# A mixture-of-experts stage whose scaled results are stored with the expert as innermost index

## The chip, the cores and the metric

The kernel runs on all 8 cores of one Trainium2 chip. Every core runs the same program on its own padded copy of the sequence and writes its own 256 output tokens; the cores do not talk to each other. The metric is the device time of the slowest core, in microseconds (us), as the median of several executions.

## The reference, cut to what matters

Four blocks follow each other on a sequence of 2048 tokens of 128 channels, each as `x = x + block(layernorm(x))`: an oscillator recurrence, a top-1 mixture of experts, a causal attention, and six layers of windowed attention with feed-forward. The change lies in the second:

```
probs = softmax(x @ Wg + bg)                  # 128 "routes"
idx   = argmax(probs);  p = probs[idx];  e_idx = idx % 8
h     = relu(x @ We[e] + be[e])               # for all 8 experts, 128 columns each
out   = sum over e of onehot(e_idx)[e] * h[e] * p
```

All arithmetic here is fp32.

## The kernel before

The stage is the function `experts`. It treats the 2048 tokens as 16 tiles of 128 tokens (tokens on the partitions), and the tiles alternate between two sets of buffers (`p = t % 2`). The order on each engine is the order in which the code is written; engines meet only at semaphores.

TensorE (PE), for tile t: a router product (L507, its bias L508), then two products of 512 columns for the 8 experts (L514) with their biases (L515) into two banks of PSUM. From tile 2 on it waits for `experts_scaled` of tile t-2 before it overwrites those banks.

VectorE (DVE), for tile t: `max` (L530), negation (L535), `max_index` (L536), two small steps that make the expert's number (L538, L540), the reciprocal `top_p` (L543), which waits for ScalarE's Exp, and `select` (L549): a row of 8 numbers per token, p at the chosen expert and 0 at the others. Then, for the tile before (u = t-1): the sum over the experts (L554, a `tensor_reduce` from 128x1024 to 128x128), the addition to `x` (L557), and the statistics of tile u-1 for the next normalisation (L523).

ScalarE (ACT), for tile t: Exp with its accumulator (L570), which waits for `max_index` of the tile, and then, once `select` is there, eight ACTIVATEs (L578), one for each expert, which read 128 columns of PSUM, apply Relu with `select[e]` as the scale, and write `scaled_exp`.

`scaled_exp` is laid out `[P, 2, N_EXP, P]`: buffer, expert, column. ScalarE therefore writes 128 neighbouring fp32 numbers, and VectorE's sum reads, for each of the 128 columns, eight numbers that lie 512 bytes apart.

When all 16 tiles are done, `normalise_and_transpose` (L97 to L123) takes the statistics of all of them before it can start, and the causal attention follows.

Of the kernel before, what the change touches and what calls it, by code (L numbers as in the profile page):

```python
# [12 lines left out]
ACT = mybir.ActivationFunctionType  # L13
ALU = mybir.AluOpType
AX = mybir.AxisListType

CORES = 8
P = 128
# [451 lines left out]
def experts(nc, r, sem):  # L470

    hT, banks = r.hT, r.banks
    with nc.Block() as block:

        @block.gpsimd
        def _(pool):

            pool.dma_start(r.k_row_f[:, :], r.d['k_rows']).then_inc(sem.rows_loaded, 16)
            pool.dma_start(r.q_row_f[:, :], r.d['q_row']).then_inc(sem.rows_loaded, 16)
            pool.wait_ge(sem.rows_loaded, 32)  # L480
            pool.tensor_copy(r.k_row[:, :], r.k_row_f[:, :]).then_inc(sem.rows_cast, 1)
            pool.tensor_copy(r.q_row[:, :], r.q_row_f[:, :]).then_inc(sem.rows_cast, 1)

        @block.sync
        def _(sp):
            sp.wait_ge(sem.rows_cast, 2)
            for half in range(2):
                at = 64 * half + PAD_ROW
                sp.dma_start(r.k_all[at:at + 4, :, :], r.k_row[:, :].unsqueeze(1).to_broadcast([4, UNITS, T])
                             ).then_inc(sem.rows_placed, 16)  # L490
                sp.dma_start(r.q_all[at:at + 1, :, :], r.q_row[:, :].unsqueeze(1).to_broadcast([1, UNITS, WIN])
                             ).then_inc(sem.rows_placed, 16)
            load_layer(sp, r, sem, 0)
            at = r.const_at["base_tab"]
            sp.dma_start(r.base_tab[:, :, :].rearrange("p a n -> p (a n)"), r.d['constants'][:, at:at + 4 * WIN]).then_inc(sem.base_loaded, 16)
            sp.wait_ge(sem.rows_placed, 64)

        @block.tensor
        def _(pe):
            pe.wait_ge(sem.wB_loaded, 32)  # L500
            for t in range(TILES):
                tok = slice(t * P, (t + 1) * P)
                if t >= 2:

                    pe.wait_ge(sem.router_exp, t - 1)
                bank = banks[t % 2]
                pe.matmul(bank[:, 0:P], hT[:, tok], r.wgate[:, :], start=True, stop=False)  # L507
                pe.matmul(bank[:, 0:P], r.ones3b[:, :], bias(r, GATE_BIAS), start=False, stop=True).then_inc(sem.routed, 1)  # L508
                if t >= 2:

                    pe.wait_ge(sem.experts_scaled, t - 1)
                for h in range(2):
                    bank = banks[2 + 2 * (t % 2) + h]
                    pe.matmul(bank[:, :], hT[:, tok], r.wexp[:, 4 * h:4 * h + 4, :].rearrange("p e f -> p (e f)"), start=True, stop=False)  # L514
                    mm = pe.matmul(bank[:, :], r.ones3b[:, :], bias(r, EXPERTS_BIAS, h * BT, BT), start=False, stop=True)  # L515
                mm.then_inc(sem.experts_made, 1)

        @block.vector
        def _(dve):
            def take_statistics(t):  # L520

                dve.wait_ge(sem.moe_added, t + 1)
                dve.bn_stats(r.stats[:, t, :], r.x[:, t, :]).then_inc(sem.stats, 1)  # L523

            for t in range(TILES + 1):
                if t < TILES:
                    p = t % 2

                    dve.wait_ge(sem.routed, t + 1)
                    dve.max(r.top8[:, p, :], banks[p][:, 0:P]).then_inc(sem.top_found, 1)  # L530
                    dve.wait_ge(sem.top_found, t + 1)
                    if t >= 2:

                        dve.wait_ge(sem.router_exp, t - 1)
                    dve.tensor_scalar(r.top_neg[:, p, :], r.top8[:, p, 0:1], -1.0, None, ALU.mult).then_inc(sem.top_neg, 1)  # L535
                    dve.max_index(r.top_at[:, p, :], r.top8[:, p, :], banks[p][:, 0:P]).then_inc(sem.index_found, 1)  # L536
                    dve.wait_ge(sem.index_found, t + 1)
                    dve.tensor_scalar(r.expert_u[:, p, :], r.top_at[:, p, 0:1], r.N_EXP - 1, None, ALU.bitwise_and).then_inc(sem.expert_found, 1)  # L538
                    dve.wait_ge(sem.expert_found, t + 1)
                    dve.tensor_copy(r.expert_f[:, p, :], r.expert_u[:, p, :]).then_inc(sem.expert_cast, 1)  # L540

                    dve.wait_ge(sem.router_exp, t + 1)
                    dve.reciprocal(r.top_p[:, p, :], r.router_sum[:, p, :]).then_inc(sem.prob_ready, 1)  # L543
                    dve.wait_ge(sem.expert_cast, t + 1)
                    dve.wait_ge(sem.prob_ready, t + 1)
                    if t >= 2:

                        dve.wait_ge(sem.experts_scaled, t - 1)
                    dve.tensor_scalar(r.select[:, p, :], r.iota8[:, :], r.expert_f[:, p, :], r.top_p[:, p, :], ALU.is_equal, ALU.mult  # L549
                                      ).then_inc(sem.selected, 1)  # L550
                if t >= 1:
                    u = t - 1
                    dve.wait_ge(sem.experts_scaled, u + 1)
                    dve.tensor_reduce(r.moe[:, u % 2, :], r.scaled_exp[:, u % 2, :, :].rearrange("p e f -> p f e"), AX.X, ALU.add  # L554
                                      ).then_inc(sem.experts_summed, 1)
                    dve.wait_ge(sem.experts_summed, u + 1)
                    dve.tensor_tensor(r.x[:, u, :], r.x[:, u, :], r.moe[:, u % 2, :], ALU.add).then_inc(sem.moe_added, 1)  # L557
                    if u >= 1:
                        take_statistics(u - 1)
            take_statistics(TILES - 1)  # L560

        @block.scalar
        def _(act):
            for t in range(TILES):
                p = t % 2
                act.wait_ge(sem.index_found, t + 1)
                act.wait_ge(sem.top_neg, t + 1)
                if t >= 2:
                    act.wait_ge(sem.prob_ready, t - 1)
                act.activation(r.junk[:, :], banks[p][:, 0:P], ACT.Exp, bias=r.top_neg[:, p, :], accum_out=r.router_sum[:, p, :]  # L570
                               ).then_inc(sem.router_exp, 1)
                act.wait_ge(sem.selected, t + 1)
                act.wait_ge(sem.experts_made, t + 1)

                if t >= 2:
                    act.wait_ge(sem.experts_summed, t - 1)
                for e in range(r.N_EXP):
                    a = act.activation(r.scaled_exp[:, p, e, :], banks[2 + 2 * p + e // 4][:, (e % 4) * P:(e % 4 + 1) * P], ACT.Relu,  # L578
                                       scale=r.select[:, p, e:e + 1])
                a.then_inc(sem.experts_scaled, 1)  # L580

# [1189 lines left out]
def program(nc, ins, out):  # L1771
    ctx = ExitStack()
    with ctx:
        r = Record()
        sem = semaphores(nc, ctx)

        def sb(name, shape, dt=fp32, within=None):
            return (within or ctx).enter_context(nc.sbuf_tensor(name, shape, dt))
# [58 lines left out]
        with ExitStack() as own:  # L1837
# [42 lines left out]
            with ExitStack() as b:  # L1880
                r.N_EXP = 8
                r.k_row_f = sb("k_row_f", [4, T], within=b)
                r.k_row = sb("k_row", [4, T], bf16, within=b)
                r.q_row_f = sb("q_row_f", [1, WIN], within=b)
                r.q_row = sb("q_row", [1, WIN], bf16, within=b)
                r.top8 = sb("top8", [P, 2, 8], within=b)
                r.top_neg = sb("top_neg", [P, 2, 1], within=b)
                r.top_at = sb("top_at", [P, 2, 8], u32, within=b)
                r.expert_u = sb("expert_u", [P, 2, 1], u32, within=b)
                r.expert_f = sb("expert_f", [P, 2, 1], within=b)  # L1890
                r.top_p = sb("top_p", [P, 2, 1], within=b)
                r.router_sum = sb("router_sum", [P, 2, 1], within=b)
                r.select = sb("select", [P, 2, 8], within=b)
                r.junk = sb("junk", [P, P], within=b)
                r.scaled_exp = sb("scaled_exp", [P, 2, r.N_EXP, P], within=b)
                r.moe = sb("moe", [P, 2, P], within=b)
                normalise_and_transpose(nc, r, sem, 1, r.hT, 0, range(TILES))
                experts(nc, r, sem)
# [209 lines left out]
```

## Time and profile before

| | |
|---|---|
| median of 3 runs | 975.03 us (974.35 to 977.66) |
| the profiled execution | 980.28 us, of which the span of the slowest core (core 7) is 977.4 us |
| other cores in that execution | 958.2 to 974.2 us |
| busy over the span of core 7 | PE 81%, DVE 65%, ACT 55%, POOL 21% |
| the experts' stage on core 7 | from about 107 to 175.9 us |

The shares are averages over very different stages and say little about this one. Durations below come from the profiled execution, core 7, where no other core is named. Times are in us from the start of the core's span.

### The profile page before, as it was taken

To read this page: it belongs to the slowest core of one execution; us is meant where nothing else is said; L and a number is where in the kernel's file an instruction comes from. 1 tells how busy PE (TensorE), PEld (TensorE's weight loads), DVE (VectorE), ACT (ScalarE), POOL (GpSimd) and SP (SyncE) were. 2 spreads that over 40 slices of the span, in tenths; PEclk is the share of its full clock that TensorE was granted. 3 is DMA by queue.
4 is the path that set the end of the run, shared out by engine and by line. 5 is a ranking of instruction groups with operands and counts; after the bars stand their busy time and mean duration, and the time that the engine had idled before them with its cause. 6 is when DMAs were issued, how large, how long until landed. Compare 5 with 4: busy or idle time off the path is not lost. (4 is left out here: it accounts for less than half of the span.)

```text
span 977.4 us, 18332 instructions; the slowest of 8 cores (958.2 to 977.4 us)
## 1 busy us (share of the span) xinstructions
PE 790.5 (81%) x6391; PEld 436.0 (45%) x6391; DVE 630.8 (65%) x1630; ACT 533.8 (55%) x1514; POOL 207.3 (21%) x255
## 2 busy tenths in 40 slices
PE   2667787662999999996898889898888989889977
PEld 1356322320232333333455545554554665566566
DVE  4997799764777777713775566466747646745662
ACT  2311566400555555573785577566746756845772
POOL 0100100100120000000562055205504522620340
PEclk9778899665899999997999989999999899987895
DMA  4100050045100000000520152025206204301210
GB/s 116 35 1 1 10 155 0 16 64 62 23 1 1 2 2 1 2 1 16 169 63 21 61 137 49 11 72 121 51 2 166 66 2 128 79 15 26 50 27 6
DMA packets 31365, 44.63 MB, mean 46 GB/s; under 512 B 6995, under 2 KB 27062, under 8 KB 30374
## 3 DMA queue, kind: packets, MB, share of 16 engines
q1 hardware_dynamic: 29100, 42.72, 18.3%
q8 instruction: 51, 0.84, 0.3%
q10 hardware_dynamic: 1470, 0.57, 0.3%
q14 instruction: 40, 0.33, 0.1%
q0 software_dynamic: 704, 0.18, 0.1%
HBM read 20.48 MB, written 0.13 MB: 21 GB/s over the span
## 5 line engine op out<-in xcount | busy, mean ns | idle before, releaser
L927 DVE TENSOR_REDUCE part_max<-psum 128x1 f32<-128x512 f32 (+3 forms) x256 | 148.4, 633 | 58.2 <-PE psum L794 55.8
L915 ACT ACTIVATE weights<-psum 128x936 f32<-128x936 f32 (+3 forms) x128 | 109.4, 884 | 100.2 <-PE psum L823 76.7
L1298 ACT ACTIVATE probs<-psum,neg_max,q_scale 128x86 f32<-128x86 f32 (+5 forms) x320 | 130.1, 424 | 44.8 <-DVE neg_max L1380 44.8
L1351 DVE TENSOR_TENSOR products<-psum,tabs 128x464 f32<-128x464 f32 (+5 forms) x192 | 89.3, 525 | 47.8 <-ACT sq_k L1268 30.1
L1436 POOL TENSOR_TENSOR probs<-probs,inv_sums 128x344 f32<-128x344 f32 (+5 forms) x96 | 63.6, 663 | 106.6 <-DVE inv_sums L1389 64.8
L794 PE MATMUL psum<-k_all,q_all 49*128 49x512 bf16 (+3 forms) x256 | 62.3, 406 | 26.6 <-DVE part_max L927 20.5
L1139 PE MATMUL psum<-ys,w_qk 128*128 128x464 f32 (+5 forms) x192 | 76.3, 523 | 8.8 <-PEq L1467 6.5
L1216 PE MATMUL psum<-turned_sb,v_win 86*64 86x54 f32 (+5 forms) x1280 | 56.9, 232 | 29.8 <-DVE turned_sb L1397 29.5
L1151 PE MATMUL psum<-w_v,ys 128*86 128x512 f32 (+5 forms) x160 | 77.9, 611 | 0.0
L1397 DVE COPY turned_sb<-psum 86x512 f32<-86x512 f32 (+5 forms) x96 | 56.8, 592 | 30.2 <-PE psum L1201 30.0
L1201 PE MATMUL psum<-ident,probs 128*86 128x128 f32 (+5 forms) x320 | 57.1, 295 | 15.2 <-ACT v_win L1259 10.5
L1216 PEld LDWEIGHTS psum<-turned_sb,v_win 86*64 86x64 f32 (+5 forms) x1280 | 50.6, 144 | 41.6 <-DVE turned_sb L1397 40.2
L1428 POOL TENSOR_TENSOR k_sum<-products,swapped 128x464 f32<-128x464 f32 (+5 forms) x48 | 47.2, 983 | 97.6 <-DMA swapped<-products 73.3
L1298 ACT ACTIVATION_READ_ACCUMULATOR probs<-psum,neg_max,q_scale 128x1 f32 x320 | 66.0, 206 | 0.0
L845 PE MATMUL psum<-weights,v_flat 128*32 128x468 f32 (+3 forms) x512 | 61.2, 541 | 1.9 <-ACT acc_sb L902 1.9
L1201 PEld LDWEIGHTS psum<-ident,probs 128*86 128x86 f32 (+5 forms) x320 | 35.3, 141 | 40.7 <-issue 30.9
L755 POOL DMA_DIRECT2D q_all<-max_rows x14 | 7.7, 552 | 213.3 <-DVE max_rows L952 213.0
L1389 DVE RECIPROCAL inv_sums<-sums 128x3 f32<-128x3 f32 (+1 forms) x96 | 16.1, 171 | 49.9 <-ACT probs L1298 49.7
L810 PEld LDWEIGHTS psum<-mask_bf,ident_bf 128*128 128x128 bf16 x128 | 12.9, 101 | 78.9 <-issue 37.1
L1307 ACT COPY attn<-psum 128x432 f32<-128x432 f32 (+11 forms) x54 | 24.7, 457 | 42.1 <-PE psum L1216 42.1
L810 PE MATMUL psum<-mask_bf,ident_bf 128*128 128x256 bf16 x128 | 36.6, 286 | 13.3 <-DMA q_all<-max_rows 12.9
L823 PE MATMUL psum<-q_all,k_all 52*128 52x468 bf16 (+3 forms) x256 | 46.4, 359 | 0.0
(240 smaller groups left out, 1512.1 us busy)
## 6 DMA issues: line engine op xcount, KB each, us to landing
w_qk<-in_w_qk SPq DMA_DIRECT2D x6, 1024.0 KB
swapped<-products SPq DMA_DIRECT2D x32, 116.0 KB, 2.3
swapped<-products SPq DMA_DIRECT2D x32, 108.0 KB, 2.3
swapped<-products SPq DMA_DIRECT2D x32, 98.0 KB, 2.2
w_v<-in_w_v SPq DMA_DIRECT2D x6, 512.0 KB
wo<-in_w_out SPq DMA_DIRECT2D x6, 512.0 KB
swapped<-products SPq DMA_DIRECT2D x32, 90.5 KB, 2.2
swapped<-products SPq DMA_DIRECT2D x32, 81.5 KB, 2.2
```

The lines of the kernel that those rows point to most:

```text
L794: mm = pe.matmul(bank[:, 0:keys], r.q_all[rows, m, qt * P:(qt + 1) * P], r.k_all[rows, m, kb * BT:kb * BT + keys], start=True, stop=not di ...
L845: mm = pe.matmul(acc[32 * strip:32 * strip + V_COLS, q0:BT], r.v_flat[:, v0:v0 + V_COLS], r.weights[:, kt % 4, half, q0:BT], start=kt0 == ...
L915: act.activation(r.weights[:, g % 4, :, q0:BT], r.pairs[g % 2][:, :, q0:BT], ACT.Exp).then_inc(sem.exp_done, 1)
L927: dve.tensor_reduce(r.part_max[:, half, qt, kb:kb + 1], slot_bank(slot)[:, 0:max_keys(qt, kb)], AX.X, ALU.max).then_inc(sem.slot_taken, 1)
L1139: pe.matmul(bank[:, 0:WIN - x0], r.w_qk[s][:, i, u * P:(u + 1) * P], r.ys[:, x0:WIN], start=True, stop=True).then_inc(sem.projected, 1)
L1151: pe.matmul(v_bank(j)[0:kc, :], r.ys[:, first:first + kc], r.w_v[s][:, half * BT:(half + 1) * BT], start=True, stop=True).then_inc(sem.v_m ...
L1201: mm = pe.transpose(t_ps[0:kc, g * P:(g + 1) * P], r.probs[:, n % 3, part, g * kc:(g + 1) * kc], r.ident[:, :])
L1216: mm = pe.matmul(o_ps[64 * part:64 * part + 64, c * qc:(c + 1) * qc], r.v_win[0:kc, c, head * DH:(head + 1) * DH], r.turned_sb[0:kc, part, ...
L1298: e = act.activation(r.probs[:, n % 3, part, g * kc:(g + 1) * kc], s_ps[part][:, g * kc:(g + 1) * kc], ACT.Exp, bias=r.neg_max[:, n % 2, i ...
L1351: dve.tensor_tensor(r.products[:, n % 2, j, x0:WIN], bank[:, 0:WIN - x0], r.tabs[:, s, j, x0:WIN], ALU.mult).then_inc(sem.multiplied, 1)
L1397: dve.tensor_copy(r.turned_sb[0:kc, part, 0:cols], t_ps[0:kc, 0:cols]).then_inc(sem.turned_copied, 1)
L1436: pool.tensor_tensor(probs, probs, r.inv_sums[:, n % 2, of_head(part)].unsqueeze(2).to_broadcast([P, lay.pairs, kc]), ALU.mult).then_inc(s ...
```

## The change

Three lines change. The tile `scaled_exp` has its last two dimensions swapped. ScalarE's eight ACTIVATEs now each write 128 numbers that lie 32 bytes apart, and VectorE's reduction reads its 1024 numbers in the order in which they lie. The same instructions run in the same order on every engine, with the same waits and the same amounts of data.

```diff
@@ experts, vector
-                    dve.tensor_reduce(r.moe[:, u % 2, :], r.scaled_exp[:, u % 2, :, :].rearrange("p e f -> p f e"), AX.X, ALU.add
+                    dve.tensor_reduce(r.moe[:, u % 2, :], r.scaled_exp[:, u % 2, :, :], AX.X, ALU.add
                                       ).then_inc(sem.experts_summed, 1)
@@ experts, scalar
-                    a = act.activation(r.scaled_exp[:, p, e, :], banks[2 + 2 * p + e // 4][:, (e % 4) * P:(e % 4 + 1) * P], ACT.Relu,
+                    a = act.activation(r.scaled_exp[:, p, :, e], banks[2 + 2 * p + e // 4][:, (e % 4) * P:(e % 4 + 1) * P], ACT.Relu,
                                        scale=r.select[:, p, e:e + 1])
@@ program
-                r.scaled_exp = sb("scaled_exp", [P, 2, r.N_EXP, P], within=b)
+                r.scaled_exp = sb("scaled_exp", [P, 2, P, r.N_EXP], within=b)
```

## Rows read from the trace of the kernel before

**Rows 1.** The spans and granted TensorE clock of the cores.

```profile
core 0: 974.2 us, clock 0.900
...
core 7: 977.4 us, clock 0.900
```

**Rows 2.** Groups of instructions, window 116 to 170 us; last column: idle before, and releaser.

```profile
L514 PE MATMUL psum<-wexp,hT 128*128 128x512 f32 x54 | 30.4, 645 | 6.8 <-ACT scaled_exp L578 6.8
...
L554 DVE TENSOR_REDUCE moe<-scaled_exp 128x128 f32<-128x1024 f32 x13 | 24.6, 1895 | 0.1
...
L570 ACT ACTIVATE junk<-psum,top_neg 128x128 f32<-128x128 f32 x14 | 5.1, 368 | 11.4 <-DVE top_at L536 11.4
```

**Rows 3.** Timeline of one tile: start, us, engine, line, idle before.

```profile
138.11 1.90 DVE L554 TENSOR_REDUCE moe<-scaled_exp 128x128 f32<-128x1024 f32 x1
138.24 2.17 ACT L578 ACTIVATE scaled_exp<-psum,select 128x128 f32<-128x128 f32 x8 [0.61 <-DVE select L549]
...
140.47 1.12 PE L514 MATMUL psum<-wexp,hT 128*128 128x512 f32 x2 [0.67 <-ACT scaled_exp L578]
...
141.24 0.37 ACT L570 ACTIVATE junk<-psum,top_neg 128x128 f32<-128x128 f32 x1 [0.83 <-DVE top_at L536]
...
142.32 2.18 ACT L578 ACTIVATE scaled_exp<-psum,select 128x128 f32<-128x128 f32 x8 [0.62 <-DVE select L549]
```

**Rows 4.** Timeline of ACT at the start of the stage.

```profile
110.65 2.18 ACT L578 ACTIVATE scaled_exp<-psum,select 128x128 f32<-128x128 f32 x8 [0.64 <-DVE select L549]
112.67 0.42 ACT L570 ACTIVATE junk<-psum,top_neg 128x128 f32<-128x128 f32 x1
...
113.82 2.18 ACT L578 ACTIVATE scaled_exp<-psum,select 128x128 f32<-128x128 f32 x8 [0.64 <-DVE select L549]
116.62 0.37 ACT L570 ACTIVATE junk<-psum,top_neg 128x128 f32<-128x128 f32 x1 [0.63 <-DVE top_at L536]
```

**Rows 5.** Timeline of ACT at the end of the stage.

```profile
169.72 0.37 ACT L570 ACTIVATE junk<-psum,top_neg 128x128 f32<-128x128 f32 x1 [0.82 <-DVE top_at L536]
...
170.79 2.18 ACT L578 ACTIVATE scaled_exp<-psum,select 128x128 f32<-128x128 f32 x8 [0.61 <-DVE select L549]
```

**Rows 6.** Timeline of DVE at the end of the stage.

```profile
173.00 1.87 DVE L554 TENSOR_REDUCE moe<-scaled_exp 128x128 f32<-128x1024 f32 x1
...
175.91 1.17 DVE L103 BATCH_NORM_AGGREGATE moments<-stats 128x2 f32<-128x6 f32 x16 [0.32 <-PEq L473]
```

**Rows 7.** Reductions of DVE over the whole span, shapes apart: busy, mean ns.

```profile
L927 DVE TENSOR_REDUCE part_max<-psum 128x1 f32<-128x512 f32 x208 | 130.7, 683 | 56.5 <-PE psum L794 55.8
L554 DVE TENSOR_REDUCE moe<-scaled_exp 128x128 f32<-128x1024 f32 x16 | 30.3, 1893 | 0.1
...
L1376 DVE TENSOR_REDUCE row_max<-psum 128x4 f32<-128x344 f32 x16 | 8.1, 506 | 0.7 <-PE psum L1187 0.7
...
L927 DVE TENSOR_REDUCE part_max<-psum 128x1 f32<-128x128 f32 x16 | 4.5, 285 | 0.2
L933 DVE TENSOR_REDUCE neg_max_c<-part_max 128x8 f32<-128x32 f32 x8 | 1.5, 187 | 0.3
```

**Rows 8.** ACTIVATEs and copies of ACT over the whole span, shapes apart.

```profile
L915 ACT ACTIVATE weights<-psum 128x936 f32<-128x936 f32 x104 | 95.5, 951 | 87.5 <-PE psum L823 76.7 <-PE psum L828 10.8
...
L117 ACT COPY hT<-psum 128x512 f32<-128x512 f32 x12 | 7.0, 586 | 9.7 <-PE psum L123 9.7
...
L915 ACT ACTIVATE weights<-psum 128x512 f32<-128x512 f32 x8 | 4.8, 597 | 10.3 <-PE psum L828 10.3
...
L907 ACT COPY v_flat<-psum 128x512 f32<-128x512 f32 x4 | 2.1, 600 | 7.0 <-PEq L605 7.0
```

**Rows 9.** Timeline of PE while it runs without a pause.

```profile
110.90 1.12 PE L514 MATMUL psum<-wexp,hT 128*128 128x512 f32 x2
...
114.22 1.13 PE L514 MATMUL psum<-wexp,hT 128*128 128x512 f32 x2
```

**Rows 10.** Core 0 in a stretch: us, busy of each engine, granted clock, DMA.

```profile
110.00:120.00 10.00, 10.00 (x15) 2.49 (x13) 4.36 (x15) 4.10 (x13) 2.51 (x3) 0.50 0.13 17
```

## The prediction

> **What bounds the kernel now.** I read the spans of the cores first. Core 7 is the slowest with 977.4 us and core 0 is next with 974.2 [rows 1], so a gain has to come on several cores to count. All cores run the same 16 tiles, so it would.
>
> Then the groups of instructions in a stretch of the experts' stage on core 7. The last column is what the reader should look at. The sum L554 had 0.1 us of idle time before it in 13 calls, while ScalarE's Exp waited 11.4 us in all for VectorE's `max_index`, and TensorE's expert products waited 6.8 us for ScalarE's results [rows 2]. ScalarE and TensorE wait, VectorE does not: the stage runs at VectorE's pace.
>
> The timeline of one tile shows how. ScalarE's Exp starts at 141.24 after an idle time of 0.83 us, its eight ACTIVATEs follow at 142.32, and the ones before had started at 138.24: a tile takes about 4.08 us [rows 3]. From the Exp at 116.62 [rows 4] to the Exp at 169.72 [rows 5] there are 13 tiles in 53.1 us, 4.085 us each. Of that VectorE spends 1.89 us in L554. After the last sum the next block starts at 175.91 with the statistics of all tiles [rows 6], and nothing that ends the stage stands elsewhere. A microsecond saved up to there is a microsecond of the span, unless something further on waits for a transfer; the transfers issued in this stage are for later layers, and they are issued at its start.
>
> **What the change removes: the stride of VectorE's read.** L554 takes 1893 ns for 1024 elements with neighbours 512 bytes apart. No sum over neighbouring columns is in the trace, but maxima are: 285 ns for 128 elements and 683 ns for 512, or 1.036 ns per element. At that slope 1024 elements cost 683 + 512 x 1.036 = 1214 ns. One could suspect that it is the 128 separate outputs that cost, and not the stride. The maximum with 8 outputs from 32 elements, read from SBUF, took 187 ns, and the line through the two one-output rows gives 285 - 96 x 1.036 = 186; the one with 4 outputs from 344 elements took 506, against 509 from the line [rows 7]. An output costs nothing there. So I take 1.21 us for the new sum and a saving of 0.68 us. The bounds are 0 (the sum is slow because it adds, and no row shows an addition without a stride) and 0.68.
>
> VectorE's tile then takes 4.085 - 0.68 = 3.405 us.
>
> **What hides it: the next two bounds.** ScalarE: from the start of an Exp to the start of the eight ACTIVATEs are 142.32 - 141.24 = 1.08 us (the read of the accumulator, the reciprocal, `select`), and from there to the next Exp, where nothing is waited for, 112.67 - 110.65 = 2.02 us [rows 3, 4]. ScalarE can do a tile in 3.10 us, 0.30 below the new pace of VectorE. TensorE: where it runs without a pause, a tile takes 114.22 - 110.90 = 3.32 us [rows 9], 0.08 below. Each expert product is made two tiles ahead in its own banks, so it is enough that TensorE keeps the pace. Both fit, narrowly.
>
> **What the change adds: the stride of ScalarE's write.** Call d the extra time of one L578 with its 128 writes 32 bytes apart. Then ScalarE's tile is 3.10 + 8d, and:
> - up to d = 0.04 us it is hidden below VectorE's 3.40 us;
> - above that, all 128 ACTIVATEs are on the path.
>
> The trace has no strided write of ScalarE. The nearest row is `v_flat`, written in runs of eight numbers with a gap of one: 600 ns for 512 elements, against 586 for the same copy without gaps [rows 8]. That has the layout's 32 bytes, but not one write per 32 bytes, so it shows only that a jump as such costs little (14 ns for 64 jumps). The lower bound is d = 0, and nothing in the edit could make a write faster. The other row is VectorE's own strided read, which costs (1893 - 1214) / 1024 = 0.66 ns per element more [rows 7]; 128 such make d = 0.085. ScalarE's slope is (951 - 597) / 424 = 0.835 ns per element [rows 8], so one more step per element is d = 0.107 and two more are 0.214. These are the ends: 0 to 0.214. Whether writes behave like reads is the open question. A read has to come back before the element can be used and a write has not, and the one written row with jumps showed next to nothing, so I take d near 0, without much confidence.
>
> The Trainium skill speaks against the change here. "Advanced Engine Details and Errata", section "SBUF Cachelines", says that an access to a different 16-byte line each time is penalised and does not separate reads from writes. The case's trace agrees for the read of L554 (1893 ns against 1214 from the line); no row shows it for a write. By that rule the write would cost too, which is the first rival below.
>
> **The sum.** Exp of tile 2 started at 116.62 after a wait of 0.63 us [rows 4], the first that a shorter sum can use. With d = 0:
> - Exp of tile 2: 116.62 - 0.68 = 115.94 (ScalarE free at 113.82 + 2.02 = 115.84);
> - Exp of tile 15: 115.94 + 13 x 3.405 = 160.21, against 169.72 [rows 5];
> - last ACTIVATEs: + 1.07 = 161.28, done at 163.46; the last sum then starts at about 163.5, against 173.00 [rows 6], 9.5 us earlier. Of the last two sums only one saves here, since the final one now waits for ScalarE;
> - the last sum itself is 0.68 shorter: 10.2 us in all on core 7.
>
> Core 0's TensorE was granted 0.50 of its clock (1.2 GHz) from 110 to 120 us, and was busy for all of it [rows 10]. Its first three or four tiles go at TensorE's pace and save nothing; 12 tiles of 0.68 are 8.2 us. It stood 3.2 us below core 7, so with 974.2 - 8.2 = 966.0 against 977.4 - 10.2 = 967.2 it does not become decisive by much, and another execution may have core 7 cold. I take 9.9 us.
>
> The profiled execution took 980.28 us, of which 977.4 are the span, so it would be 970.4. It stood 5.3 us above the median of the plain runs, 975.03. Taken from the median: 965.1, rounded 965.
>
> **The rivals.**
> 1. *The write costs as much as one more step.* d = 0.107: two tiles of ACTIVATEs before the Exp of tile 2 put it at 115.84 + 16 x 0.107 = 117.56. ScalarE's tile is 3.96, so Exp 15 is at 169.04, the last ACTIVATEs at 170.11, done at 173.15. The last sum starts 0.2 us later than now and is 0.68 shorter: -0.5 us, 974.5. Here the skill's rule would leave the time where it is. For it: VectorE's read pays such a price. Against it: rows 8. Chance 0.20.
> 2. *The write costs what VectorE's read does*, d = 0.085: ScalarE's tile is 3.78, and the same chain gives -3.3 us, 972. Chance 0.13.
> 3. *The write costs more* (slower than before). The point from which it decides: in this regime the end moves by 128d (16 for tiles 0 and 1, 104 for 13 tiles, 8 for the last), so with -0.5 at 0.107 it is zero at d = 0.111, and +2.9 us at 0.134. With two more steps per element, d = 0.214, the tile is 4.81 us and the end 13.1 us later: 988. TensorE would show longer waits for L578. Chance 0.15.
> 4. *The sum stays at 1.89 us* because it is the adding that is slow; with a cheap write the kernel stays at 975, with d = 0.107 as well, since 3.96 is under 4.085. For it: all other reductions are maxima. Against it: nothing but rows 7. Chance 0.10.
>
> **How the numbers follow.** The forecast (d up to 0.04, fast sum) has 0.42, and the rivals 0.20, 0.13, 0.15 and 0.10. About 0.3% (2.9 us) is what a measurement of this kernel can tell from no change. Faster by more: 0.42 plus most of rival 2, 0.54. Slower by more: rival 3 and a little beside it, 0.17. Same: 0.29. Range: the forecast's own is 962 to 968 (a different core, a few more tiles at TensorE's pace, the clock of later stages falling differently). To leave out no more than 2 in 10 it has to reach over rivals 1, 2 and 4 and into the mild part of rival 3, d = 0.14 or +4 us: 962 to 979.
>
> **What would show it in the profile after.**
> - L554 near 1.21 us (right), or near 1.89 (rival 4).
> - L578: eight in a row spanning 2.18 us (right); 2.8 to 3.0 (rivals 1 and 2); above 3.1 (rival 3).
> - The wait before Exp for `top_at`: from 0.83 to some 0.15 us. If it is zero and VectorE's reciprocal waits for ScalarE instead, ScalarE is the bound.
> - TensorE's wait for `scaled_exp` before L514, now 0.67 us, nearly gone.
> - L103's statistics at about 165.7 instead of 175.91 on a core whose TensorE is warm.
>
> It would be wrong if a strided write is not posted freely, which is the whole of the doubt, or if TensorE with its 0.08 us of slack fell to the lower clock in the stage: a tile is 9 matmuls, and at 1.2 GHz core 0 did 15 in 10 us, so 6 us a tile [rows 10].

## The result, and the profile after

The changed kernel is faster. Its time is 0.9911 of the time before, 95% interval 0.9883 to 0.9939, from 16 executions of each: of 979 us that is 8.7 us less (6.0 to 11.5). Such a ratio leaves out executions slowed by a lower clock on one die, or over 1.5% above the kernel's fastest, seven of the changed kernel's 16; with the three of them whose dies were alike (979.1 to 979.5 us) its mean would be 972.7 us and not 970.5, and the gain about 6.5 us, an estimate. Measured again later the ratio was 0.9932 (0.9893 to 0.9971), of 980 us 6.7 us less (2.8 to 10.5). The forecast, 965.1 of 975.0, is a ratio of 0.990.

The profiled execution took 979.23 us because of core 1, whose TensorE was at the lower clock more than the others' (0.890); the rows below are core 7's, where TensorE was at 1.00 for nearly the whole stage in both kernels, so that they can be set beside [rows 2 to 6]. First the groups of instructions, window 115 to 160 us (busy, mean ns | idle before, releaser).

```profile
L578 ACT ACTIVATE scaled_exp<-psum,select 128x128 f32<-128x128 f32 x107 | 30.9, 492 | 8.2 <-DVE select L549 8.2
L514 PE MATMUL psum<-wexp,hT 128*128 128x512 f32 x54 | 30.4, 645 | 0.0
L554 DVE TENSOR_REDUCE moe<-scaled_exp 128x128 f32<-128x1024 f32 x13 | 15.8, 1212 | 0.1
...
L570 ACT ACTIVATE junk<-psum,top_neg 128x128 f32<-128x128 f32 x14 | 5.1, 367 | 0.4 <-DVE top_at L536 0.2
```

Three things are to be seen against [rows 2]. The sum takes 1212 ns, where it took 1895. Two idle times are gone: 0.4 us is left before Exp (11.4 before) and nothing before TensorE's expert products (6.8). ScalarE's wait for `select` stays, 0.62 us a tile as in [rows 3]: `select` comes after Exp in the same tile. And each ACTIVATE of L578 lasts 492 ns, where the same ACTIVATE without the stride takes 383 (in the rows of the first experiment below): the strided write has a price. The timeline of a tile shows where that price went.

```profile
147.10 1.21 DVE L554 TENSOR_REDUCE moe<-scaled_exp 128x128 f32<-128x1024 f32 x1
147.22 2.30 ACT L578 ACTIVATE scaled_exp<-psum,select 128x128 f32<-128x128 f32 x8 [0.62 <-DVE select L549]
...
149.54 0.37 ACT L570 ACTIVATE junk<-psum,top_neg 128x128 f32<-128x128 f32 x1
...
150.48 1.21 DVE L554 TENSOR_REDUCE moe<-scaled_exp 128x128 f32<-128x1024 f32 x1
150.61 2.29 ACT L578 ACTIVATE scaled_exp<-psum,select 128x128 f32<-128x128 f32 x8 [0.62 <-DVE select L549]
```

Eight ACTIVATEs span 2.29 us, against 2.17 in [rows 3]. From start to start that is (2.29 - 0.492) / 7 = 0.257 us each, against (2.17 - 0.383) / 7 = 0.255: they start as often as before, and only the end of the last one comes 0.11 us later. The tile is 3.38 to 3.39 us (before: 4.07). Where Exp waits for nothing, at the start of the stage, the changed kernel has it 112.24 - 110.21 = 2.03 us after the start of the eight, against 2.02 in [rows 4]:

```profile
109.12 0.37 ACT L570 ACTIVATE junk<-psum,top_neg 128x128 f32<-128x128 f32 x1
...
110.21 2.29 ACT L578 ACTIVATE scaled_exp<-psum,select 128x128 f32<-128x128 f32 x8 [0.64 <-DVE select L549]
112.24 0.40 ACT L570 ACTIVATE junk<-psum,top_neg 128x128 f32<-128x128 f32 x1
```

The end of the stage, VectorE's timeline:

```profile
163.09 1.22 DVE L554 TENSOR_REDUCE moe<-scaled_exp 128x128 f32<-128x1024 f32 x1 [0.71 <-ACT scaled_exp L578]
...
165.36 1.17 DVE L103 BATCH_NORM_AGGREGATE moments<-stats 128x2 f32<-128x6 f32 x16 [0.32 <-PEq L473]
```

The first Exp of the kernel before, on the same core:

```profile
109.56 0.37 ACT L570 ACTIVATE junk<-psum,top_neg 128x128 f32<-128x128 f32 x1
```

From the first Exp to L103 core 7 took 165.36 - 109.12 = 56.24 us, against 175.91 - 109.56 = 66.35 before [rows 6]: 10.1 us less.

### The profile page after: what moved, and what is told of

The parts are those of the page before. It is cut to its first block and busy times, and to the rows that moved or that the text cites. A ratio compares the mean times of both kernels' runs of the same rounds, so it can differ in the third digit from the quotient of the medians.

```text
span 976.8 us, 18332 instructions; the slowest of 8 cores (950.6 to 976.8 us)
## 1 busy us (share of the span) xinstructions
PE 804.1 (82%) x6391; PEld 439.9 (45%) x6391; DVE 619.9 (63%) x1630; ACT 536.8 (55%) x1514; POOL 207.3 (21%) x255
## 5 line engine op out<-in xcount | busy, mean ns | idle before, releaser
L1151 PE MATMUL psum<-w_v,ys 128*86 128x512 f32 (+5 forms) x160 | 81.4, 634 | 0.0
L1201 PE MATMUL psum<-ident,probs 128*86 128x128 f32 (+5 forms) x320 | 56.2, 292 | 15.2 <-ACT v_win L1259 10.3
L578 ACT ACTIVATE scaled_exp<-psum,select 128x128 f32<-128x128 f32 x128 | 37.0, 494 | 20.6 <-DVE select L549 7.6
```

What stands on the lines that cost most here:

```text
L1151: pe.matmul(v_bank(j)[0:kc, :], r.ys[:, first:first + kc], r.w_v[s][:, half * BT:(half + 1) * BT], start=True, stop=True).then_inc(sem.v_m ...
L1201: mm = pe.transpose(t_ps[0:kc, g * P:(g + 1) * P], r.probs[:, n % 3, part, g * kc:(g + 1) * kc], r.ident[:, :])
```

## The experiments

**The read alone.** Is the sum's read the whole gain, and does the strided write hold anything back?

```diff
-  r.scaled_exp[:, u % 2, :, :].rearrange("p e f -> p f e")
+  r.scaled_exp[:, u % 2, :, :].rearrange("p e f -> p (e f)").rearrange("p (f e) -> p f e", e=r.N_EXP)
```

> ScalarE writes 128 neighbouring numbers as in the kernel before, and the sum reads its 1024 numbers in the order in which they lie. It then adds eight neighbouring columns of one expert instead of the eight experts, so the output is another one; sizes, instructions and waits are those of the kernel before. Theory A (the read is the whole gain, the strided write costs nothing that is waited for): sum 1.21 us, tile 3.32 to 3.40 us, the kernel 8 to 10 us faster than before, so equal to the changed kernel within 1 us. Theory B (the strided write holds the changed kernel back: its ACTIVATEs last 110 ns longer): this kernel is clearly faster than the changed one, with tiles well under 3.3 us. Theory C (it is the new order of the data and not the stride of the read that counts, for instance through what ScalarE and VectorE touch at the same time): the sum stays above 1.3 us.

It took 0.9900 of the time before (0.9870 to 0.9929), as far as the intervals tell the same as the changed kernel. Its groups, window 135 to 155 us of core 2:

```profile
L514 PE MATMUL psum<-wexp,hT 128*128 128x512 f32 x24 | 13.5, 645 | 0.0
L578 ACT ACTIVATE scaled_exp<-psum,select 128x128 f32<-128x128 f32 x48 | 13.1, 383 | 3.9 <-DVE select L549 3.9
L554 DVE TENSOR_REDUCE moe<-scaled_exp 128x128 f32<-128x1024 f32 x6 | 7.3, 1213 | 0.1
L570 ACT ACTIVATE junk<-psum,top_neg 128x128 f32<-128x128 f32 x6 | 2.2, 368 | 0.8
```

The sum is as short as in the changed kernel while the ACTIVATEs are back at 383 ns, and the tile is the same 3.38 to 3.39 us. Theory A stands; theories B and C (a sum above 1.3 us) fall. The one trace that the strided write leaves in the tile is before Exp: 0.8 us of idle time in 6 calls here, 0.4 us in 14 in the changed kernel, whose eighth ACTIVATE ends 0.11 us later.

**The write alone.** The opposite half: ScalarE writes at 32 bytes' distance, the sum still jumps 512 bytes.

```diff
-  r.scaled_exp[:, u % 2, :, :]
+  r.scaled_exp[:, u % 2, :, :].rearrange("p f e -> p (f e)").rearrange("p (e f) -> p f e", e=r.N_EXP)
```

> ScalarE writes with 32 bytes between neighbours as in the changed kernel, and the sum reads eight numbers 512 bytes apart as in the kernel before. It mixes experts and columns, so the output is another one. Theory A: sum 1.89 us, tile 4.08 us, time as before (within 0.3%); eight ACTIVATEs span 2.29 us instead of 2.18, since only the end of the last one shows the slower write, and the wait of Exp for max_index stays above 0.7 us (0.83 now). Theory B (each write costs 0.11 us of ScalarE's time): the eight span about 3.0 us, Exp waits for nothing (ScalarE's tile 3.96), time still about as before.

It took 0.9969 of the time before (0.9944 to 0.9995). The interval just leaves out no change, but nothing in the stage accounts for a gain of 0.3%: its tile is 0.05 us longer than before, as the rows below show. The timeline of ScalarE, then of VectorE, on core 2:

```profile
144.26 0.37 ACT L570 ACTIVATE junk<-psum,top_neg 128x128 f32<-128x128 f32 x1 [0.75 <-DVE top_at L536]
...
145.34 2.30 ACT L578 ACTIVATE scaled_exp<-psum,select 128x128 f32<-128x128 f32 x8 [0.61 <-DVE select L549]
148.39 0.37 ACT L570 ACTIVATE junk<-psum,top_neg 128x128 f32<-128x128 f32 x1 [0.75 <-DVE top_at L536]
```

```profile
145.21 1.95 DVE L554 TENSOR_REDUCE moe<-scaled_exp 128x128 f32<-128x1024 f32 x1
...
176.49 1.87 DVE L554 TENSOR_REDUCE moe<-scaled_exp 128x128 f32<-128x1024 f32 x1
```

The eight ACTIVATEs span 2.30 us and Exp still waits 0.75 us, where theory B wanted 3.0 us and no wait. One thing was not expected: the sum takes 1947 ns (its median) and not 1893, and the tile 4.12 us and not 4.07. VectorE's jumping read goes 3% slower while ScalarE's jumping write runs beside it. The last sum of the stage (176.49) shows that it is the write beside it: nothing is written then, and it takes 1.87 us, as the last one of the kernel before does [rows 6]. In the changed kernel the read no longer jumps, and its 1212 ns are those of the read alone (1213): nothing of this is left there.

**Half of the sum.** What comes next behind VectorE?

```diff
-  r.scaled_exp[:, u % 2, :, :]
+  r.scaled_exp[:, u % 2, :, 0:4]
```

> The changed kernel, with a sum over only 4 of the 8 experts (the output lacks the others): the sum reads 512 numbers, in runs of four. By the slope of the maxima it lasts 0.68 us instead of 1.21, so VectorE's tile would be 2.86 us. Theory A (TensorE, 3.32 us a tile, is next): the tile falls from 3.39 to 3.32 us and the kernel gains about 1 us over the changed one, 9 to 10.5 us against before; VectorE waits 0.4 us or more per tile. Theory D (there is nothing close behind VectorE): the tile falls to 2.9 or to ScalarE's 3.1 us, and the kernel gains another 4 to 7 us.

0.9920 of the time before (0.9886 to 0.9954): no more than the changed kernel. Core 6, window 120 to 165 us:

```profile
L514 PE MATMUL psum<-wexp,hT 128*128 128x512 f32 x52 | 31.5, 686 | 0.0
L554 DVE TENSOR_REDUCE moe<-scaled_exp 128x128 f32<-128x512 f32 x12 | 8.1, 679 | 0.1
...
L543 DVE RECIPROCAL top_p<-router_sum 128x1 f32<-128x1 f32 x12 | 2.0, 164 | 7.4 <-ACT junk L570 7.4
```

The sum fell to 679 ns, and yet the tile only to 3.32 us on all eight cores, while VectorE's reciprocal now waits 0.62 us per tile. 3.32 is TensorE's pace in [rows 9], and it has no idle time. ScalarE's eight ACTIVATEs now start 0.08 us after TensorE's last product for the same tile ends (at 143.18 and 143.26 on core 6), so it is TensorE that they wait for. Of 0.53 us taken from VectorE 0.07 came through. This was theory A for the tile; the gain of about 1 us that it wanted over the changed kernel is below what the intervals can tell. The changed kernel stands right before TensorE's limit.

**The accesses by themselves.** Added to the changed kernel, with nobody waiting for them:

```diff
+  for n in (128, 256, 512):                 # ScalarE, ahead of its first Exp
+      for step in (1, 2, 4, 8):
+          burst(n, step)                    # 4 ACTIVATEs with a scale, writes 4 * step bytes apart
+  for step in (1, 4, 8):
+      burst(P, step, scaled=False)          # 4 plain copies
...
+  for op in (ALU.add, ALU.max):             # VectorE, after its last statistics
+      for step in (1, 2, 4, 8):
+          sums(<256 numbers, 4 * step bytes apart>, 32, op)      # 3 reductions
+      sums(<256 numbers, 512 bytes apart>, 32, op)
+      sums(<1024 numbers, 512 bytes apart>, P, op)
+      sums(<1024 neighbours>, P, op)
```

> The changed kernel with instructions added that nobody waits for: ScalarE, before its first Exp, four ACTIVATEs in a row with a scale per partition for each of 128, 256 and 512 numbers and each distance of 4, 8, 16 and 32 bytes between the numbers written, then four plain copies of 128 numbers at 4, 16 and 32 bytes; VectorE, after its last statistics, three reductions in a row (adding, then taking the maximum) of 256 numbers 4, 8, 16 and 32 bytes apart, of 256 and 1024 numbers 512 bytes apart, and of 1024 neighbours. Theory A (a written number in a place of its own takes two steps of 0.83 ns, hidden as long as that is shorter than the pitch of ACTIVATEs): a pitch of 0.257 us at every distance for 128 numbers; for 256 about 0.43 us at 16 and 32 bytes against 0.36; for 512 about 0.85 to 0.95 against 0.58; plain copies of 128 at 32 bytes a little slower than at 4. Theory E (a write is posted free, and the 110 ns are something else): the same pitch at all distances for all three sizes. Reads: adding and maximum take the same at the same distance (0.42 us for 256 neighbours, 1.21 for 1024, 1.89 for 1024 at 512 bytes); if the skill's page is right on 16-byte lines, 8 bytes are free and 16, 32 and 512 bytes cost alike, 0.17 us more for 256 numbers. If adding is what is slow, the maxima at 512 bytes stay at 1.21.

ScalarE in the stretch of each burst on core 6 (stretch, its length, then busy time of the four, and last TensorE's clock and the transfers, which do not matter here; the rows are 128 numbers at 4, 8, 16 and 32 bytes, 256 at 4 and 16, 512 at 4 and 16, and the plain copy of 128 at 4 and 16):

```profile
109.20:110.37 1.17, 1.14 (x4) 0.81 0.00 0
110.38:111.55 1.17, 1.15 (x4) 0.62 0.08 28
111.56:112.84 1.28, 1.26 (x4) 0.50 0.02 2
112.85:114.14 1.29, 1.26 (x4) 0.50 0.00 0
114.15:115.74 1.59, 1.57 (x4) 0.50 0.00 0
...
117.36:119.52 2.16, 2.13 (x4) 0.50 0.30 28
...
121.70:124.14 2.44, 2.42 (x4) 0.50 0.26 25
...
126.65:130.59 3.94, 3.91 (x4) 0.50 0.81 185
...
134.60:135.39 0.79, 0.77 (x4) 0.50 0.82 327
135.40:136.47 1.07, 1.05 (x4) 0.50 1.01 365
```

Neighbours and numbers 8 bytes apart cost the same; at 16 bytes the price is there in full, and 32 bytes cost no more. A further number costs (2.42 - 1.57) / 1024 = 0.83 ns between neighbours and (3.91 - 2.13) / 1024 = 1.74 ns at 16 bytes: the write does take a second step. Four ACTIVATEs of 512 pay 1.49 us for it, four of 256 pay 0.56, and four of 128 only 0.12, the longer end of the last one. 128 x 1.74 = 222 ns is less than the 257 ns after which the next ACTIVATE with a scale starts anyway. The plain copies, which start sooner after each other, pay 0.28 us for four of 128. Theory A again, with 0.47 us from start to start for 256 numbers at 16 bytes where it wanted 0.43; E falls.

VectorE's three reductions (adding: 256 numbers at 4, 8, 16, 32 and 512 bytes, then 1024 at 512 bytes and 1024 neighbours; then the maximum of 1024 at 512 bytes and of 1024 neighbours):

```profile
206.64:207.71 1.07, 1.05 (x3) 0.50 0.00 0
207.72:208.82 1.10, 1.07 (x3) 0.50 0.00 0
208.83:210.46 1.63, 1.61 (x3) 0.50 0.00 0
210.47:212.14 1.67, 1.64 (x3) 0.50 0.00 0
212.15:213.73 1.58, 1.56 (x3) 0.50 0.00 0
213.74:219.19 5.45, 5.43 (x3) 0.50 0.00 0
219.20:222.71 3.51, 3.47 (x3) 0.50 0.00 0
...
229.84:235.29 5.45, 5.43 (x3) 0.50 0.00 0
235.30:238.79 3.49, 3.47 (x3) 0.50 0.00 0
```

Adding and maximum are the same to 0.01 us at either distance, so it is the distance and not the adding, which ends the fourth rival of the prediction. The step again lies between 8 and 16 bytes. The rule of the Trainium skill ("Advanced Engine Details and Errata", section "SBUF Cachelines"), a penalty for a different 16-byte line at each access, agrees with both sets of rows, the reads and the writes. Two numbers 8 bytes apart still share such a line (1.07 us against 1.05 for the reads), two numbers 16 bytes apart never do (1.61).

**The changed kernel again, and TensorE's slow first tiles.** On 17 of 24 cores in three profiles of the kernel before, and on 9 of 16 in two of the changed one, the stage starts with slow tiles of over 5 us, mostly three of them, of 5.3 to 6.0 us. This was one of the prediction's doubts. Two kernels give TensorE work to do while it waits for VectorE before the stage, and the second one also after it; nobody reads the results.

> The changed kernel itself, for comparison on one chip with the two kernels run beside it: 0.99 of the time before, 0.987 to 0.994. On cores whose TensorE starts the stage at 1.2 GHz, tiles 0 to 2 take 5.3 to 6.0 us and from 72 us (first Exp to the statistics) the stage falls to about 63.3; on those that start at 2.4 GHz from 66.4 to 56.2.

```diff
             project(BLOCKS - 1)
+            for i in range(12):
+                pe.transpose(turned_ps[:, 0:P], r.ident[:, :], r.ident[:, :])
...
+            if k in WARM:                     # (1,); in the second kernel (1, 2)
+                for i in range(16):
+                    pe.transpose(r.banks[7][:, 0:P], r.ident[:, :], r.ident[:, :])
             for i, t in enumerate(tiles):
                 pe.wait_ge(sem.x_normed, k * TILES + i + 1)
...
                 mm.then_inc(sem.experts_made, 1)
+            for i in range(36):               # second kernel only, behind the last expert product
+                pe.transpose(banks[6][:, 0:P], r.ident[:, :], r.ident[:, :])
```

> The changed kernel with 12 transposes of the identity by TensorE after its last product of the oscillators' block and 16 more ahead of the transposes that precede the experts, where it waits for VectorE; nobody reads them. Theory F (the first three or four tiles go at TensorE's pace, on most cores, because it stood idle from 97 to 102 us and was then granted 0.50): the granted clock stays at 1.0 in that stretch, no core has tiles of 5.3 or 6.0 us, and the cores that had them gain up to 7 us; the slowest core gains 2 to 6 us on average over the changed kernel. Theory G (the lower clock comes at its own times, whatever TensorE does here): as many cores as before have slow first tiles, and the time is that of the changed kernel within 0.3%.

> As the kernel with transposes ahead of the experts, with 36 more after TensorE's last expert product and 16 ahead of the transposes that follow the experts. Theory F: TensorE's transposes (L123) and the key and query projections after the experts run at 2.4 GHz too, which took 0.27 us and 0.59 us a matmul at 1.2 GHz; another 2 to 4 us less. Theory G: no gain.

The ratios to the time before were 0.9932 (0.9893 to 0.9971) for the changed kernel, 0.9930 (0.9892 to 0.9968) with work ahead, and 0.9898 (0.9860 to 0.9936) with both. The core that had it worst in the changed kernel's first profile, core 1:

```profile
105.00:110.00 5.00, 4.08 (x10) 1.82 (x9) 1.78 (x9) 2.40 (x3) 1.30 (x2) 0.50 0.03 7
110.00:120.00 10.00, 10.00 (x17) 3.07 (x16) 3.36 (x12) 3.69 (x16) 2.44 (x2) 0.50 0.14 15
120.00:130.00 10.00, 10.00 (x15) 2.91 (x15) 6.07 (x22) 4.44 (x19) 0.00 (x0) 0.50 0.59 164
130.00:140.00 10.00, 10.00 (x27) 3.49 (x27) 6.81 (x27) 7.42 (x28) 0.00 (x0) 0.97 0.66 218
```

What matters in these rows is the granted clock, third from the end: 0.50 for 25 us although TensorE is busy for 4.08 of the first 5 us and all of the next 20, 15 to 17 matmuls in 10 us, and then 0.97 with 27. With work ahead the stage still had tiles of over 5 us on three of eight cores, and with both on five. Without it it was four of eight in one profile of the changed kernel and five in the other. The filling did act ahead of the stage: from 100 to 105 us the granted clock was 1.00 on all sixteen cores with it, and 0.50 to 0.80 without. But on those eight cores it then fell to 0.50 at the start of the experts, from 105 to 115 us. So the filling does not keep the slow tiles away, and theory F, as put, falls; what starts the lower clock there is open. Eight cores per profile are too few to exclude a smaller effect. Whether both fillings are better than none is not settled either: 0.9898 and 0.9932 have intervals that overlap.

**Is something given back after the stage?** In the timed runs the mean over all cores fell by 8 to 10 us, but the profiles' stages had become 10.3 us shorter on average. A part of the 10.3 is chance: like with like, a core without slow first tiles gains 10.1 us, one with three of them 8.7 and one with four 8.0, and the profiles of the changed kernel happened to have fewer such cores (9 of 16 against 17 of 24). With the mix of before the gain of the stage is about 9.1 us, an estimate from these figures, and the 8 to 10 us of the timed runs need no loss elsewhere. All the same I looked at the next stretch, from L103 to the clearing of the accumulator (L977), in which TensorE makes the projections of the causal attention. The kernel before was profiled twice more, and one kernel has only the filling after the experts (the last two pieces of the diff above).

> The changed kernel with 36 transposes of the identity after TensorE's last expert product and 16 ahead of those of the normalisation that follows; nobody reads them. From the statistics (L103) to the clearing of the accumulator (L977) the cores took 24.2 us on average in the kernel before and 26.1 and 25.7 us in two profiles of the changed one. Theory H (1.5 to 2 us of the gain are given back there, since TensorE, which now ends the experts without a pause and then idles, works a part of the projections at 1.2 GHz): the stretch falls to 24 us or less on average, the rest of the profile stays, and the kernel is 1 to 3 us faster than the changed one. Theory I (the two profiles fell badly by chance): the stretch stays between 24 and 26.5 us and the time is the changed kernel's.

> The kernel before, for a second profile. Theory H: from L103 to L977 about 24.2 us on average over the cores, as in its first profile. Theory I: anything from 24 to 26.

> The kernel before, for a third profile; as for the second one.

| mean over eight cores, us | first Exp to L103 | L103 to L977 |
|---|---|---|
| before, three profiles | 70.70, 70.79, 70.43 | 24.18, 24.25, 24.37 |
| changed, two profiles | 59.87, 60.79 | 26.07, 25.75 |
| read alone | 61.31 | 25.03 |
| write alone | 69.05 | 25.40 |
| half of the sum | 57.97 | 23.40 |
| filling ahead | 58.61 | 25.71 |
| filling both | 60.27 | 24.15 |
| filling after | 57.64 | 24.46 |

The changed kernel's second stretch is 1.5 and 1.8 us longer than the mean of before: it takes over 26 us on 12 of 16 cores, against 7 of 24. Core 7 before, and then after the change, in the last part of the projections (TensorE's busy time and count come first, the granted clock third from the end):

```profile
190.00:195.00 5.00, 5.00 (x28) 3.31 (x27) 4.53 (x8) 3.27 (x6) 2.22 (x5) 1.00 0.28 59
195.00:200.00 5.00, 4.00 (x21) 2.61 (x21) 0.00 (x0) 0.00 (x0) 0.52 (x1) 1.00 0.57 90
```

```profile
180.00:185.00 5.00, 5.00 (x26) 3.36 (x26) 4.24 (x7) 3.05 (x6) 2.46 (x5) 0.94 0.31 65
185.00:190.00 5.00, 5.00 (x17) 3.24 (x17) 0.00 (x0) 0.00 (x0) 0.28 (x1) 0.50 0.57 91
```

The same matmuls, with no idle time before them in either, run at 1.00 before and at 0.50 (1.2 GHz) after, 17 instead of more than 25 in 5 us. The kernels with filling after the experts are back at 24.15 and 24.46 us, near the 24 us or less that theory H said. But the last of them took 0.9942 of the time before (0.9906 to 0.9978), not less than the changed kernel: the gain there does not show in the whole time. And two rows of the table speak against the shorter stage as the cause. With half of the sum the stage is shorter still, and the stretch takes 23.40 us, less than before; with the write alone VectorE's tile is as long as before, and it takes 25.40. So the two profiles of the changed kernel do have a longer stretch, on core 7 at a lower clock, but that the change brings this about is not shown, and what starts the lower clock there is open.

## Why the prediction came out, step by step

**What bounds the stage: right.** VectorE set the pace. With its sum shortened by 0.681 us the tile fell from 4.07 to 3.385 us, and Exp's wait for `max_index` and TensorE's wait for ScalarE went with it.

**The new sum: right.** 1.21 us forecast from the slope of the maxima, 1.212 measured. The fourth rival (it is the adding) is ruled out by the probe.

**The write: the outcome right, its reason wrong.** I took the price d near 0 because a write might not have to wait, and put down any price, up to 0.107, as time between one ACTIVATE and the next. The rule behind rival 1 held: a number in a line of its own takes a second step, 0.91 ns in the bursts of 512, and an ACTIVATE of 128 lasts 109 ns longer, within 2% of the 107 worked out. What failed was my conversion. I added d to a start-to-start time of which only 107 ns is data; the other 150 hide it. The next Exp can start 2.03 us after the eight instead of 2.02, so for ScalarE's tile d is about 0.001; only what waits for the end of the eighth sees 0.11 us, once a tile. That the price was not paid was luck as far as my reason goes, and it was close: 222 ns of writing stand under a pitch of 257, and with ACTIVATEs that start sooner after each other, as the plain copies do, a part of rival 1's price would have been paid (the copies pay 0.07 us each).

**The two bounds behind: right.** The half sum stopped at 3.32 us, TensorE's figure from [rows 9]. Exp was to wait 0.15 us and waits hardly at all (0.4 us in 14), since the eight before it end 0.11 us later; with the unstrided write it does wait (0.8 us in 6). The last sum waits for ScalarE, 0.71 us, as the sum had it.

**The sum of the stage: right.** 10.2 us forecast on core 7, 10.1 measured. Cores with a slow TensorE at the start: 8.2 forecast; of the cores with the same four slow tiles core 2 had taken 74.25 us and core 1 now took 66.32, 7.9 less; with three slow tiles it is 8.7 less, where 13 tiles of 0.68 would be 8.8.

**From the stage to the kernel: the term that was mis-sized, if one was.** Of 10.2 us for a core without slow first tiles and 8.2 for one with four, I took 9.9, close to the first. Measured are 8.7 and 6.7, with 9.9 inside both intervals, so the runs do not establish a miss. But in four of the five profiles of the two kernels the slowest core is one with three or four slow first tiles (core 7 in the first is the exception), and such a core gains 8.0 to 8.7 us: the lower of my two figures was the one to take. "A microsecond saved up to there is a microsecond of the span" is neither shown nor refuted beyond that. The stretch after the stage took 1.5 and 1.8 us longer in the changed kernel's profiles, on core 7 at a lower clock; I had looked for transfers that somebody waits for and not for the clock. Whether the change causes this is open, as said above.

## What to carry to other kernels

Put the jump on the engine that has time per instruction to spare. The layout decided only which of two engines jumps: VectorE had 1024 numbers in one instruction with nothing to hide a second step under, ScalarE had eight instructions of 128 with 150 ns of other time each. Before trusting that, compare the writing time at the strided rate (1.74 ns a number) with the start-to-start time of the instructions, not with their duration. And when cores differ, count the gain for the kind of core that is mostly the slowest, here one whose TensorE starts the stage at the lower clock, and compare profiles of several cores like with like.

## What the runs showed of the hardware beyond that

- VectorE reading and ScalarE writing SBUF in fp32: 4 and 8 bytes between numbers are alike; 16 bytes and more cost 0.64 to 0.77 ns per number more for VectorE's reads (1.04 without) and 0.91 ns more for ScalarE's writes (0.83 to 1.74, from bursts of 512). 512 bytes are slightly cheaper for VectorE than 32 (1.56 against 1.64 us for three times 256).
- The jumping read is slowed further by a jumping write beside it: 1893 to 1947 ns for the sum, and 1.87 us in both kernels for the last one, beside which nothing is written.
- TensorE was granted 0.50 of its clock for 25 us on core 1 while it was busy almost without a pause. The same program had this at the start of the stage on some of its eight cores and not on others, and it made the stage of the changed kernel 66.3 us long there and 56.2 us on core 7. Transposes that nobody reads kept the clock at 1.00 until the stage began, and it fell to 0.50 in the stage's first microseconds all the same on 8 of 16 cores.
